# A graph layer whose table blocks are made in three products each, with the one-hots of its edge sums moved from VectorE to ScalarE

### What is the reference?

```python
h = relu(layernorm(x))
xj0, xj1 = split(h[dst])                      # 64 scalars, 32 x 3 vectors
e0, e1 = edge_attr[:, 3:4], edge_attr[:, None, :3]
m0, m1 = tp(xj0, xj1, e0, e1, wm000, wm011, wm101, wm110)   # products of node and edge
d0, d1 = xj0 @ lm0 / 8, einsum('euk,uv->evk', xj1, lm1) / sqrt(32)
agg = segment_sum(merge(m0 + d0, m1 + d1), src, N)          # per edge: A + B * attribute, ...
u0, u1 = tp(h0, h1, agg0, agg1, wu000, wu011, wu101, wu110)
out = x + h + merge(u0 + h0 @ lu0 / 8, u1 + einsum('euk,uv->evk', h1, lu1) / sqrt(32))
```

### Which lines change?

In stage 1 the seven products of a block become three (one with N = 192, one with N = 32 and one with N = 288); the two products with `ident` that added x are gone, and GpSimd adds x from the copied block (`add_x`, two operations a block). ScalarE copies a block out in one operation of 512 instead of three, into one of four slots instead of two. 22 blocks are turned after lists 4 to 25, one behind each, and the last three behind all lists. In stage 2 ScalarE makes the one-hots as relu(1 - |node - n|), by an Abs for each tile of 128 edges and one Relu for both, without waiting for the gather. VectorE no longer makes them; it makes A + B * attribute in one scalar_tensor_tensor a tile, which replaces ScalarE's scaling and VectorE's addition.

```diff
@@ -180,13 +180,14 @@
 
         hT = eb("hT", [M0, 2, B])
         h1T = eb("h1T", [V, 2, B])
-        tab = eb("tab", [B, 2, ZH])
+        TABS = 4
+        tab = eb("tab", [B, TABS, 512])
         U0 = eb("U0", [M0, 3 * M0 + M1])
         U1 = eb("U1", [V, 3 * V])
         cps = early.enter_context(nc.psum_tensor("count_prefix", [P, 2, 512], f32))
         psH = early.enter_context(nc.psum_tensor("psH", [P, 512], f32))
         psTab = early.enter_context(nc.psum_tensor("psTab", [P, 2, 512], f32))
-        tab_stored = [sem(f"tab_stored{i}") for i in range(2)]
+        tab_stored = [sem(f"tab_stored{i}") for i in range(TABS)]
         n_small = []
         pconst = early.enter_context(nc.psum_tensor("psum_consts", [P, 512], f32))
         iw_ps = pconst[:, 0:P]
@@ -197,6 +198,8 @@
 
         FIRST_RELU = 3
 
+        LATE = 3
+
         def relus_after(i):
             return [b for b in range(NB) if FIRST_RELU + b // 2 == i]
 
@@ -204,7 +207,11 @@
 
         def turned_after(i):
 
-            return [b for b in range(NB) if 4 + b * (NL - 6) // NB == i]
+            return [b for b in range(NB - LATE) if 4 + b * (NL - 4) // (NB - LATE) == i]
+
+        def added_after(i):
+
+            return [b - 1 for b in turned_after(i - 2) if b > 0]
 
         with early, nc.Block() as block:
 
@@ -270,15 +277,16 @@
                     sp.dma_start(h0t_dram[b, :, :], hT[:, slot, :]).then_inc(h0T_stored[slot], 16)
                     sp.wait_ge(s["tab_copied"], b + 1)
                     for r0, r1 in SPLITS:
-                        sp.dma_start(tv[r0:r1, b, 0:ZH], tab[r0:r1, slot, :]).then_inc(tab_stored[slot], 16)
-                    if b == 17:
+                        sp.dma_start(tv[r0:r1, b, 0:ZH], tab[r0:r1, b % TABS, 0:ZH]).then_inc(tab_stored[b % TABS], 16)
+                    if b == 12:
                         sp.wait_ge(s["h_ready"], 2 * NB)
                         for r0, r1 in SPLITS:
                             sp.dma_start(hv[r0:r1, :, :], h_sb[r0:r1, :, :]).then_inc(s["h_stored"], 16)
                             sp.dma_start(tv[r0:r1, :, ZH:TW], h_sb[r0:r1, :, M0:D]).then_inc(s["h_stored"], 16)
                 sp.wait_ge(s["h_stored"], 64)
+                for i in range(TABS):
+                    sp.wait_ge(tab_stored[i], 32 * ((NB + TABS - 1 - i) // TABS))
                 for i in range(2):
-                    sp.wait_ge(tab_stored[i], 32 * ((NB + 1 - i) // 2))
                     sp.wait_ge(h0T_stored[i], 16 * ((NB + 1 - i) // 2))
 
             @block.gpsimd
@@ -323,6 +331,18 @@
                 pool.tensor_tensor(U0[:, 2 * M0 + M1:], U0[:, 2 * M0 + M1:], ident[0:M0, 0:M0], ALU.add
                                    ).then_inc(s["U_ready"], 1)
                 pool.tensor_tensor(U1[:, 2 * V:], U1[:, 2 * V:], ident[0:V, 0:V], ALU.add).then_inc(s["U_ready"], 1)
+
+                def add_x(b):
+
+                    pool.wait_ge(s["tab_copied"], b + 1)
+                    pool.tensor_tensor(hx_sb[:, b, 0:M0].rearrange("p (i f) -> p i f", i=2),
+                                       hx_sb[:, b, 0:M0].rearrange("p (i f) -> p i f", i=2),
+                                       tab[:, b % TABS, 2 * D:512].rearrange("p (i f) -> p i f", f=M1)[:, 1:6:4, :],
+                                       ALU.add).then_inc(s["x_added"], 1)
+                    pool.tensor_tensor(hx_sb[:, b, M0:D].rearrange("p (u k) -> p u k", k=3),
+                                       hx_sb[:, b, M0:D].rearrange("p (u k) -> p u k", k=3),
+                                       tab[:, b % TABS, 2 * D + M0:3 * D].rearrange("p (k u) -> p u k", k=3),
+                                       ALU.add).then_inc(s["x_added"], 1)
 
 
                 for i in range(NL + LAG):
@@ -348,6 +368,10 @@
                         pool.indirect_dma_start(
                             rec_dram, bass.IndirectOffsetOnAxis(ap=dest[:, k, j:j + 1], axis=0),
                             stage[:, j % RING, k * WREC:(k + 1) * WREC], None).then_inc(scattered[j % RING], 16)
+                    for b in added_after(i):
+                        add_x(b)
+                for b in range(NB - LATE - 1, NB):
+                    add_x(b)
                 for r in range(RING):
                     pool.wait_ge(scattered[r], 16 * SPLIT * ((NL - r + RING - 1) // RING))
 
@@ -381,13 +405,10 @@
 
                     slot = b % 2
                     act.wait_ge(s["tab_ready"], b + 1)
-                    if b >= 2:
-                        act.wait_ge(tab_stored[slot], 32 * (b // 2))
-                    act.activation(tab[:, slot, :], psTab[0:B, slot, 0:ZH], ACT.Copy).then_inc(s["tab_copied"], 1)
-                    act.activation(hx_sb[:, b, 0:M0], psTab[0:B, slot, ZH:ZH + M0], ACT.Copy).then_inc(s["x_added"], 1)
-                    act.activation(hx_sb[:, b, M0:D].rearrange("p (u k) -> p u k", k=3),
-                                   psTab[0:B, slot, ZH + M0:512].rearrange("p (k u) -> p u k", k=3), ACT.Copy
-                                   ).then_inc(s["x_added"], 1)
+                    if b >= TABS:
+                        act.wait_ge(tab_stored[b % TABS], 32 * (b // TABS))
+                        act.wait_ge(s["x_added"], 2 * (b - TABS) + 2)
+                    act.activation(tab[:, b % TABS, :], psTab[0:B, slot, :], ACT.Copy).then_inc(s["tab_copied"], 1)
 
                 def copy_sums(i):
                     act.wait_ge(s["lists_summed"], i + 1)
@@ -425,6 +446,9 @@
                             copy_table(b - 1)
                         copy_turned(b)
                 stage_list(NL - 1)
+                for b in range(NB - LATE, NB):
+                    copy_table(b - 1)
+                    copy_turned(b)
                 copy_table(NB - 1)
 
             @block.tensor
@@ -463,19 +487,14 @@
                     pe.wait_ge(s["hT_copied"], 2 * b + 2)
                     pe.wait_ge(s["U_ready"], 2)
                     if b >= 2:
-                        pe.wait_ge(s["x_added"], 2 * b - 2)
+                        pe.wait_ge(s["tab_copied"], b - 1)
                     h0, h1, to = hT[:, slot, :], h1T[:, slot, :], psTab[0:B, slot, :]
-                    pe.matmul(to[:, 0:2 * D].rearrange("p (i f) -> p i f", i=2)[:, :, 0:M0], h0,
-                              U0[:, 0:2 * M0].rearrange("p (i f) -> p i f", i=2), start=True, stop=True)
-                    pe.matmul(to[:, 0:2 * D].rearrange("p (i f) -> p i f", i=2)[:, :, M0:D], h1,
-                              U1[:, 0:2 * V].rearrange("p (i f) -> p i f", i=2), start=True, stop=True)
-                    pe.matmul(to[:, 2 * D:ZH], h0, U0[:, 2 * M0:2 * M0 + M1], start=True, stop=True)
-                    pe.matmul(to[:, ZH:ZH + M0], h0, U0[:, 2 * M0 + M1:], start=True, stop=False)
-                    pe.matmul(to[:, ZH:ZH + M0], ident[0:B, 0:B], hx_sb[:, b, 0:M0], start=False, stop=True)
-                    pe.matmul(to[:, ZH + M0:512], h1, U1[:, 2 * V:], start=True, stop=False)
-                    pe.matmul(to[:, ZH + M0:512].rearrange("p (k u) -> p k u", k=3), ident[0:B, 0:B],
-                              hx_sb[:, b, M0:D].rearrange("p (u k) -> p k u", k=3), start=False, stop=True
-                              ).then_inc(s["tab_ready"], 1)
+                    thirds = to[:, 0:3 * D].rearrange("p (i f) -> p i f", i=3)
+                    pe.matmul(thirds[:, :, 0:M0], h0, U0[:, 0:3 * M0].rearrange("p (i f) -> p i f", i=3),
+                              start=True, stop=True)
+                    pe.matmul(to[:, 3 * D:512], h0, U0[:, 3 * M0:], start=True, stop=True)
+                    pe.matmul(thirds[:, :, M0:D], h1, U1[:, :].rearrange("p (i f) -> p i f", i=3),
+                              start=True, stop=True).then_inc(s["tab_ready"], 1)
 
                 def turn_list(i):
                     pe.wait_ge(s["sums_copied_out"], i + 1)
@@ -494,6 +513,9 @@
                             multiply_block(b - 1)
                         turn_block(b)
                 turn_list(NL - 1)
+                for b in range(NB - LATE, NB):
+                    multiply_block(b - 1)
+                    turn_block(b)
                 multiply_block(NB - 1)
 
             @block.vector
@@ -692,9 +714,10 @@
         O = sums.enter_context(nc.sbuf_tensor("O", [P, NSLOT, GT, 2 * B], f32))
         rv = sums.enter_context(nc.sbuf_tensor("rv", [P, 2, GT, 3, M1], f32))
         nodes = sums.enter_context(nc.sbuf_tensor("node_numbers", [P, 2 * B], f32))
+        one = sums.enter_context(nc.sbuf_tensor("one", [P, 1], f32))
         gp = sums.enter_context(nc.psum_tensor("G_part", [P, NPART, 512], f32))
         q = {n: sem(n) for n in (
-            "numbers_made", "G_zeroed", "G_added", "one_hots", "products", "edge_products", "G_part_ready",
+            "numbers_made", "G_zeroed", "G_added", "one_hots", "products", "distances", "G_part_ready",
             "rv_step", "indices_made", "weights_loaded", "weights_scaled")}
         gathered = [sem(f"gathered{i}") for i in range(NSLOT)]
```

(32 more changed lines are left out.)

### What did one profiled run look like?

How to read it: one execution, slowest core, us unless ns; L and a number is a source line. 1 busy time by engine, 2 the same in 40 slices (tenths; PEclk the granted TensorE clock), 3 DMA queues, 4 the chain that set the end, 5 groups by cost and what they waited for, 6 DMA issues and landing times. The chain is left out here.

```text
span 1254.8 us, 24360 instructions
## 1 busy us (share of the span) xinstructions
PE 1066.5 (85%) x7738; PEld 906.5 (72%) x7738; DVE 1033.3 (82%) x1889; ACT 530.1 (42%) x1772; POOL 870.7 (69%) x703
## 2 busy tenths in 40 slices
PE   0269998928889889898888988989899999999998
PEld 0268887928788888788888878888566666666665
DVE  8986464238888888888888888887699999999998
ACT  1014431212222222223242222221788888888884
POOL 2044444457666766677676676663899999999996
PEclk9979898969999999999999999989899999999999
DMA  6001115189755655656565565553333433334430
GB/s 148 0 8 47 41 42 135 34 127 249 215 164 161 179 162 163 174 155 172 160 178 160 163 180 161 161 161 102 70 82 89 97 82 78 78 82 95 92 80 9
DMA packets 96177, 148.53 MB, mean 118 GB/s; under 512 B 54281, under 2 KB 71876, under 8 KB 96092
## 3 DMA queue, kind: packets, MB, share of 16 engines
q0 software_dynamic: 29440, 100.86, 29.2%
q1 hardware_dynamic: 66652, 46.62, 17.3%
HBM read 134.42 MB, written 13.01 MB: 117 GB/s over the span
## 5 line engine op out<-in xcount | busy, mean ns | idle before, releaser
L805 PE MATMUL G_part<-Z,O 128*125 128x192 f32 x1736 | 473.6, 356 | 101.9 <-DVE G L843 76.8
L755 POOL DMA_INDIRECT Z<-table,idx x434 | 420.9, 970 | 180.7 <-issue 114.4
L805 PEld LDWEIGHTS G_part<-Z,O 128*125 128x125 f32 x1736 | 271.3, 197 | 119.3 <-issue 113.3
L779 ACT ACTIVATE Z<-Z,rec_all 128x160 f32<-128x160 f32 x434 | 162.1, 420 | 431.7 <-DMA Z<-table,idx 431.6
L806 PEld LDWEIGHTS G_part<-Z,O 128*125 128x125 f32 x1736 | 319.3, 196 | 0.0
L806 PE MATMUL G_part<-Z,O 128*125 128x96 f32 x1736 | 319.1, 267 | 0.0
L958 ACT ACTIVATE pairs<-agg,hs 125x64 f32<-125x64 f32 x784 | 201.7, 337 | 0.0
L823 DVE TENSOR_SCALAR O<-node_numbers,rec_all 128x250 f32<-128x250 f32 x434 | 137.8, 359 | 65.3 <-issue 51.8
L1123 POOL TENSOR_TENSOR q<-hs,agg 125x1024 f32<-125x1024 f32 x75 | 142.3, 1926 | 23.4 <-ACT agg L946 21.4
L450 PE MATMUL list_sums<-work 121*96 121x128 f32 x832 | 109.5, 297 | 39.2 <-DVE work L628 39.2
L450 PEld LDWEIGHTS list_sums<-work 121*96 121x96 f32 x832 | 106.6, 183 | 40.4 <-issue 28.3
(11 more groups left out here) (173 smaller groups left out, 1438.7 us busy)
## 6 DMA issues: line engine op xcount, KB each, us to landing
hb<-h0t_dram SPq DMA_DIRECT2D x50, 500.0 KB, 6.1
Z<-table,idx POOLq DMA_INDIRECT x434, 3.5
table<-tab SPq DMA_DIRECT2D x25, 154.0 KB
hx_sb<-in_x SPq DMA_DIRECT2D x1, 1750.0 KB
h_dram<-h_sb SPq DMA_DIRECT2D x1, 1750.0 KB
hs<-h_dram SPq DMA_DIRECT2D x25, 70.0 KB
out<-res SPq DMA_DIRECT2D x25, 70.0 KB
rec_dram<-zeros SPq DMA_DIRECT2D x1, 1302.0 KB, 7.5
```

Source lines behind the costliest of these rows:

```text
L755: pool.indirect_dma_start(Z[:, slot, j, 0:TW], None, table, bass.IndirectOffsetOnAxis(ap=idx[:, t:t + 1], axis=0)).then_inc(gathered[slot] ...
L779: act.activation(Z[:, slot, j, ZB:ZS], Z[:, slot, j, ZB:ZS], ACT.Copy, scale=rec_all[:, t, 5:6]).then_inc(q["edge_products"], 1)
L805: pe.matmul(to, of, Z[:, slot, j, 0:GW], start=j == 0, stop=False)
```

### How fast was the old version?

| what | value |
|---|---|
| median of 3 runs | 1257.95 us (1256.64 to 1258.6) |
| profiled execution | 1256.57 us, span 1254.8 us |
| busy over the span | PE 1066.5, DVE 1033.3, ACT 530.1, POOL 870.7 us |
| stage 1, last part, 90 to 260 us | PE busy 153.59 of 170, DVE 78.46, ACT 49.66, POOL 71.14, PEclk 0.88 |
| stage 2, 263 to 877 us | PE busy 523.03 of 614, DVE 515.46, ACT 169.64, POOL 420.92, PEclk 0.95, DMA share 0.65 |
| marks of stage 2 | first load of records 260.59, first gather 263.10, last gather 861.62, last addition to `G` 879.95 us |

### Faster or slower?

Faster: a run takes 7.0% less time than it did.

The changed kernel takes 1169.54 us (median of 4 runs, 1167.28 to 1172.23) against 1257.3 us before: ratio 0.9305, 95% interval 0.928 to 0.9331, 88 us less. The profiled executions differ by 1254.8 - 1170.2 = 84.6 us of span.

What follows compares the result with a forecast made beforehand. TensorE was taken to bound stage 1 and VectorE stage 2, with GpSimd next. From 1258 us, 22 us come off in stage 1 and 52 us in stage 2, giving 1184 us, range 1163 to 1208.

Steps and rivals of the forecast that it cites:

- stage 2's sum: Stage 2: about 565 us instead of 617, 52 us less, with GpSimd's gathers as the next limit.
- The products of a block: Stage 1, on TensorE: three products at about 1.4 us replace seven at 2.29 us; 25 blocks give back about 22 us.
- The even places: Stage 1: no gain given; three blocks behind the lists lengthen the tail about 5 us beyond the 5 us taken out.
- VectorE in stage 2: Stage 2: VectorE sets the 2.84 us a group, its operations filling about 2.5; the change takes some 0.5 us off.
- GpSimd as the next limit: Stage 2: once VectorE is relieved, gathers limit at 1.23 us each, 535 us for 434.
- its three operations: Stage 2, on ScalarE: two Abs and one Relu take about 2.0 us a group, below GpSimd's 2.47.
- The way to a slower kernel: Stage 2: ScalarE's operations with their wait take 3.0 us a group, stage 655 us, kernel 1274 us; slower 0.03.
- Stage 3: The kernel's last stage, after stage 2: claimed to stay as it was, with no term in the sum.

### Why the time came out lower than predicted, with the direction right

The prediction was 1184 us, in a range of 1163 to 1208; the kernel took 1169.5 us. The direction and the limits named were right, and stage 2's sum held (52 us less predicted, 47 measured). The miss of 14 us comes from stage 1, whose gain was put at 22 us and was 41.6; the 5 us that stage 2 fell short and the 4 us by which stage 3 grew took part of it back. The other 4 us lie between the medians and the two profiled executions, from which the stages are read.

**Main cause.** Two stages gave about the same. Stage 1 (to the first load of records) shrank from 260.6 to 219.0 us: TensorE, its limit, needs 1.25 us instead of 2.29 for a block's products, and the blocks are spread evenly; the products and their single copy gave 30.5 us of it, the places 11.1. Stage 2 (first gather to last addition) shrank from 616.9 to 569.6 us, because the one-hots left VectorE, its limit. Of the four ways to share that work, the stage took 616.9 us with one-hots on VectorE and scaling on ScalarE (before), 658.6 with one-hots and the fused operation both on VectorE, 567.4 with one-hots and scaling both on ScalarE, and 569.6 with one-hots on ScalarE and the fused operation on VectorE (after). The place of the one-hots decides: moving them alone, with the scaling left on ScalarE, took the stage from 616.9 to 567.4 us. The fused operation gives nothing (569.6 us with it, 567.4 without), and costs 42 us where VectorE is the limit.

**The products of a block**, predicted at 1.4 us instead of 2.29, some 0.9 us a block and 22 us in all: the mechanism was right and the term somewhat small. The trace after has 1.25 us, 1.04 less, 26 us for 25 blocks. With the three products alone, blocks at their old places, stage 1 ended 30.5 us sooner and the kernel took 1181.0 us; the other 4 us weren't separated by a run. Over the lists the granted clock was 0.93 there and 0.89 before.

**The even places: the step that failed.** The prediction gave the places no gain, only a cost for the three blocks put behind the lists, 5 us of tail beyond the 5 us that they take out of the lists; and that cost isn't in its 22 us, which is the products' 25 x 0.9 alone (with it the sum would have been 17 us, and the kernel 1189). On the chip the places gave 11.1 us net. The lists became 18.7 us shorter and the tail 7.6 us longer. Of the 18.7, 5.8 us are work moved behind the last sum (four blocks, since one stands behind the last list, of 1.46 us of products and turns each), and 7.5 us are waits of TensorE for ScalarE's copies: 12.6 us within the lists with the old places, 5.1 with the new. The rest goes with the granted clock over the lists, 0.93 and 0.97, and wasn't tried by itself. Before, five of the 20 lists had two blocks behind them. There TensorE waited for ScalarE's copies, three times 0.9 us, once 1.9 and once 5.5, and the next sum took 4.9 to 6.0 us instead of 3.66, in one of them 5.32 us at a granted clock of 0.67. The prediction read one block behind a list that had only that one, and there no wait shows. The large stores of h, also moved earlier, are part of the 11 us: the list at which TensorE waits for the transfers behind them cost 10.7 us over the pitch at the old place, where it also had two blocks, and 6.4 at the new one.

**VectorE in stage 2**, predicted to be the limit and to lose 0.5 us a group: right as a limit; the size was 0.3 us, from 2.39 (which the prediction read as about 2.5) to 2.06 - 2.11 us a group. The one-hots took 0.52 us with them, and the two fused operations cost 0.19 us more than the addition that they replace. That didn't matter, since GpSimd took over as the limit first.

**GpSimd as the next limit**, predicted at 1.23 us a gather and 535 us for 434: right, and shown by gathering once a group instead of twice, with the other rows left out, which took the stage to 533.0 us. The size was small: 1.29 us and 559 us. A gap of 0.30 us stands before every gather; where the slot had last been freed by TensorE the profile books that gap as a wait for TensorE, and the prediction left those out (62.7 us in its row, with real waits among them). After the change 51 such waits total 15.5 us, 0.30 each. The prediction's 565 us for the stage came near the measured 569.6 by luck in part: its 30 us for the start, the end and some waits covered the 24 us missing from the gathers, while the stage's end, from the last gather to the last addition, is 10.7 us.

**ScalarE**, predicted at 2.0 us a group for its three operations: its turn is 1.53 us where it doesn't wait, and it waits for slots, not the others for it. The profile books some of TensorE's waits on its Relu, but at one of them, at 544.0 us, that group's Relu had ended at 526.0. The way to a slower kernel, 3.0 us a group, was far off.

**Stage 3**, predicted unchanged: 374.9 us before, 379.1 after. It was 379.0 with the blocks at their old places and 374.3 to 376.6 in the other three kernels. It is slower in the trace after near its start and its end, and there the granted clock was lower: 0.71 against 0.85 in the 35 us from the last addition, 0.91 against 0.94 in the last 40. Why the clock was lower stays open.

### What carries over to other kernels?

Where one engine sets a stage, look for work of it that waits for nothing: the one-hots need no gathered row and could move to an engine that stood idle for most of the stage. A fused operation is worth what it takes from the limiting engine: here it put 0.19 us a group on VectorE to relieve ScalarE, which had time. When small jobs are threaded between the main steps of TensorE, space them one to a step, and read the pitch of every step and not of a typical one, since a wait of 1 us can slow the work behind it too.

### What did the runs show of the hardware?

From the first start to that of the next operation, two fused operations of 160 elements a partition held VectorE 0.77 us, where one addition of 320 elements held it 0.59: the same elements, 0.19 us more. Back to back, GpSimd starts an indirect gather of 128 rows every 1.25 to 1.29 us, 0.95 to 0.98 us of it in the instruction and 0.30 ahead of it, though the engine waits for nothing; that pitch, not the 3.5 us from issue to landing, bounds the stage. Behind a wait of 0.9 us on TensorE the next sum, 3.66 us elsewhere, took 5.32 us at a granted clock of 0.67; with three products and the blocks at their old places, three of five waits of 0.8 to 7.8 us were followed by a slower sum, and two, of 1.9 and 1.06 us, were not.
